# Score masks ahead of the maxima's masks in each pair of rounds

### What does this kernel compute?

```python
# attention a, for all heads
scores = (gt * scores_cross + (1.0 - gt) * scores_conv) * scale
scores = jnp.where(causal[None, None], scores, -jnp.inf)
attn = jax.nn.softmax(scores, axis=-1)
out = jnp.einsum('bhqk,bkhd->bqhd', attn, V).reshape(b, s, H * hd)

# attention b
rel = jnp.arange(seqlen)[:, None] - jnp.arange(seqlen)[None, :]
mask = jnp.where((rel >= 0) & (rel < WINDOW), 0.0, NEG_INF)
scores = jnp.einsum('bhqd,bhkd->bhqk', q, k) * scale + mask
attn = jax.nn.softmax(scores, axis=-1)

# the whole
x = x + attn_a(layernorm(x)); x = x + ffn(layernorm(x))
x = x + attn_b(layernorm(x)); x = x + ffn(layernorm(x))
```

### Which lines change?

The wide masks of the maxima, with their two waits, are moved behind the three masks of the scores; the near mask of the maxima stays last. The order is now: wide scores, near scores, wide maxima, near maxima. Waits go with the masks they guard. The function is used in both attentions.

```diff
                     maxima, scores = ps_scores[1], ps_scores[0]
-                    if live(n):
-                        if r == 0:
-                            pe.wait_ge(a.stack, 4 * n + 4)
-                        if r or later(n):
-                            pe.wait_ge(a.max, 8 * n + 2 * r)
-                        mask_wide(maxima, causal[:], window, 1)
                     if live(b):
                         if u == 0:
                             pe.wait_ge(a.negmax_rows, 16 * HG * (b + 1))
...
                         mask_wide(scores, window_kq[:, 0, :], window_kq, 0)
                         mask_near(scores, window_kq[:, 0, :])
                     if live(n):
+                        if r == 0:
+                            pe.wait_ge(a.stack, 4 * n + 4)
+                        if r or later(n):
+                            pe.wait_ge(a.max, 8 * n + 2 * r)
+                        mask_wide(maxima, causal[:], window, 1)
                         bank_0_read(b, u)
                         mask_near(maxima, causal[:])
```

### What did one profiled run look like?

One profiled execution on the slowest core, in us unless ns is written; L12 is line 12 of the kernel. 1 busy time (PEld: TensorE's weight loads), 2 busy tenths in 40 slices (PEclk: granted clock), 3 DMA queues, 4 the chain that ended last, 5 costly groups with the idle time before them and its releaser, 6 DMA issues.

```text
span 2216.9 us, 53910 instructions
## 1 busy us (share of the span) xinstructions
PE 1871.3 (84%) x18888; PEld 1400.3 (63%) x18888; DVE 1664.7 (75%) x4757; ACT 1183.5 (53%) x2094; POOL 819.1 (37%) x863
## 2 busy tenths in 40 slices
PE   2899999999982999999269999999999739999990
PEld 1555555555552999999135555555555439999990
DVE  4578888888866777777646788888888667777772
ACT  1466666566651666666126655656665426666650
POOL 0002223222234666666500122222222436666565
PEclk9899999999995999999659999999999869999995
DMA  3000000000003677677500000000000047677758
GB/s 106 3 3 16 16 18 18 16 17 18 18 23 115 224 229 234 226 233 234 162 1 4 8 18 18 16 15 17 18 18 18 22 141 233 225 235 228 231 199 232
DMA packets 127732, 212.07 MB, mean 96 GB/s; under 512 B 16456, under 2 KB 97994, under 8 KB 127178
## 3 DMA queue, kind: packets, MB, share of 16 engines
q1 hardware_dynamic: 109898, 172.74, 24.5%
q0 software_dynamic: 17408, 35.95, 4.8%
q10 hardware_dynamic: 256, 1.07, 0.2%
HBM read 167.49 MB, written 42.24 MB: 95 GB/s over the span
## 4 chain that ended last, share of the span: by engine, by line
PE 33%; issue 23%; DVE 21%; POOL 16%; DMA 3%; ACT 2%; SPq 1%; POOLq 0%; DVEq 0%; ACTq 0%
POOL y_by_token L591 11%; DVE negmax L1005 8%; PE ps_scores L1388 6%; PE ps_scores L1379 5%; DVE negmax L1000 5%; PE ps_scores L1424 4%; POOL probs L586 4%; PE ps_scores L1392 3%; PE ps_scores L1432 3%; PE ps_o L1457 3%; PE ps_scores L1480 1%; PE ps_work L1351 1%; PE ps_work L1318 1%; DMA w<-y_by_token 1%; PE ps_work L1325 1%
## 5 line engine op out<-in xcount | busy, mean ns | idle before, releaser
L667 ACT ACTIVATE probs<-ps_scores 128x1536 f32<-128x1536 f32 x256 | 372.1, 1453 | 91.3 <-PE ps_scores L1436 91.3
L591 POOL DMA_INDIRECT y_by_token<-probs,y_row x288 | 339.0, 1177 | 164.7 <-POOL probs L586 117.2
L631 ACT ACTIVATE gelu<-ps_scores,w 128x256 f32<-128x256 f32 x576 | 241.6, 470 | 245.7 <-PE ps_scores L1225 245.7
L884 DVE SCALAR_TENSOR_TENSOR probs<-ps_scores,w,gelu 128x256 f32<-128x256 f32 x576 | 252.3, 480 | 154.0 <-ACT gelu L631 154.0
L1223 PE MATMUL ps_scores<-moe_hi 128*128 128x256 f32 x1152 | 351.2, 305 | 4.0 <-DVE moe_lo L907 4.0
L548 POOL DMA_INDIRECT x_by_slot<-rows,slot_now x256 | 251.1, 981 | 252.5 <-DVE rows L1144 184.8
L1000 DVE TENSOR_REDUCE negmax<-ps_scores 128x4 f32<-128x512 f32 x256 | 176.7, 690 | 205.8 <-PE ps_scores L1432 204.1
L1225 PE MATMUL ps_scores<-moe_hi,moe_lo 128*128 128x256 f32 x1152 | 327.0, 284 | 0.0
L1224 PE MATMUL ps_scores<-moe_lo,moe_hi 128*128 128x256 f32 x1152 | 326.8, 284 | 0.0
L1005 DVE TENSOR_REDUCE negmax<-ps_scores 128x4 f32<-128x1024 f32 x256 | 311.0, 1215 | 0.0
L1234 PE MATMUL ps_scores<-w,probs 128*128 128x128 f32 x2304 | 304.5, 275 | 2.0 <-DVE probs L884 2.0
(11 more groups left out here) (213 smaller groups left out, 4425.7 us busy)
## 6 DMA issues: line engine op xcount, KB each, us to landing
w<-in_experts SPq DMA_DIRECT2D x144, 836.0 KB, 4.3
x_slots<-x_by_slot SPq DMA_DIRECT2D x144, 130.0 KB, 4.4
w<-y_by_token SPq DMA_DIRECT2D x64, 256.0 KB, 4.0
y_by_token<-probs,y_row POOLq DMA_INDIRECT x288, 3.4
qk_stack<-negmaxT SPq DMA_DIRECT2D x256, 8.0 KB
x_by_slot<-rows,slot_now POOLq DMA_INDIRECT x256, 2.4
out<-x SPq DMA_DIRECT2D x4, 1024.0 KB, 9.2
x_by_slot<-in_no_rows ACTq DMA_DIRECT2D x8, 130.0 KB, 3.8
```

What stands on the lines that cost most here:

```text
L591: pool.indirect_dma_start(out=y_by_token, in_=y[:, par, s_, :], in_offset=None, out_offset=bass.IndirectOffsetOnAxis(ap=y_row[:, par, s_:s ...
L631: last = nc.scalar.activation(gelu[:, c, :], ps_gate(c), ACT.Gelu, bias=w[:, par, B_GATE + c:B_GATE + c + 1])
L667: nc.scalar.activation(probs[:, u % 2, :], scores, ACT.Exp).then_inc(a.exp, 1)
L884: last = nc.vector.scalar_tensor_tensor(hid[:, par % 2, c, :], ps_up(c), w[:, par, B_UP + c:B_UP + c + 1], gelu[:, c, :], ALU.add, ALU.mult)
```

### How long did it take before?

| | us |
|---|---|
| median of 3 runs | 2228.64 |
| lowest and highest run | 2225.17, 2233.17 |
| profiled execution, its own time | 2218.69 |
| span of the profiled execution | 2216.9 |
| TensorE (PE) busy | 1871.3 (84%) |
| VectorE (DVE) busy | 1664.7 (75%) |
| ScalarE (ACT) busy | 1183.5 (53%) |
| attention a, about | 60 to 560 |
| attention b, about | 1200 to 1720 |

### What was predicted before the run?

The path was taken to run through VectorE's wide reduction, which releases TensorE's masks and strip matmuls. Gains of 9 and 7 us made 16, taken as 14 for batches giving less: 2214 us, range 2202 to 2227.

### Did it help?

About level: a run takes 0.49% less time than it did.

| | before | with the change |
|---|---|---|
| median, us (7 runs each) | 2227.46 | 2218.72 |
| lowest and highest, us | 2224.33, 2233.17 | 2211.67, 2220.01 |
| ratio of times | | 0.9951, 95% interval 0.9933 to 0.9968 |
| profiled execution, us | 2218.69 | 2219.12 |
| span of the profiled execution, us | 2216.9 | 2217.3 |

What follows compares the result with a forecast made beforehand.

Steps and rivals of the forecast that it cites:

- Round 0 gains the idle time ahead of its masks: Score masks fill TensorE's idle time before the wide reduction ends: 0.35 us a batch gained in first attention, 0.39 in second.
- Round 1 loses: All six masks stand behind the exponential, which ends after the wide reduction: 0.07 us charged in first attention, 0.18 in second.
- In rounds 2 and 3 the order is free: TensorE reaches the masks late there, with both waits over, so the order neither gains nor loses.
- The sum for the second attention: Round 0's gain less round 1's loss over 32 batches: 32 x (0.39 - 0.18) = 7 us.
- The sum for the first attention: Round 0's gain less round 1's loss over 32 batches: 32 x (0.35 - 0.07) = 9 us.
- The way to the other side: Exponential releases later in more rounds, or its delay in round 1 starts an exponential-masks loop: about 2239 us; slower 0.10.

### Why was the prediction right, and where its sizes were off?

Forecast were 2214 us and a faster kernel; measured were 2218.7 us, 8.7 us less than before (ratio 0.9951, interval 0.9933 to 0.9968).

The main cause of the outcome: in round 0 of each batch TensorE stood idle for the end of VectorE's wide reduction while the exponential that the three score masks need was long over. With the score masks first, they fill that time. With the new order in round 0 alone the kernel took 2206.9 us, 20 us less than before, and the batch period of attention b (from one copy of the transposed maxima to the next, once a batch) fell from 19.25 to 18.78 us. The same order in round 1 costs something back: there the exponential ends last, and all six masks now stand behind it. With the new order in round 1 alone attention b's period rose to 19.45 us. The two add up: 19.25 - 0.47 + 0.20 = 18.98, the period with the whole change.

Point by point:

- Round 0 gains the idle time ahead of its masks. This held. Predicted were 0.35 us a batch in the first attention and 0.39 in the second, measured 0.29 and 0.46. In the second attention the sum counted the idle time alone. With no wait the first mask also starts 0.06 us before the recorded end of the matmul ahead of it: from that matmul's start to the mask's it was 0.67 us before and is 0.21 after, 0.46 less. In the first attention the same distance shrinks by as much (from 314.17 to 314.85 before, from 330.29 to 330.50 after: 0.68 and 0.21 us), but a release that the sum had left out for this round takes part of it back: the near mask of the maxima needs bank 0 of its buffer, which ScalarE's copy (L689) still empties. In one batch of the changed kernel that copy ended at 331.29 us and the near mask began at 331.35, 0.39 us after the two wide masks before it had begun; in the same batch the near mask of the scores followed its two wide masks after 0.23 us, so the copy costs 0.16. The prediction took 0.35 of 0.40 us without saying what the rest was; that it came near is in part luck, as both of these terms were left out and they have opposite signs. That the copy caps the gain is read from the rows; no run moved it.
- Round 1 loses. This held, and the sizes too: charged were 0.07 and 0.18 us, measured 0.08 and 0.19. In the second attention the charge equals the distance between two row ends, the exponential at 1405.84 and the wide reduction at 1404.44 + 1.22 = 1405.66. In the first attention these ends differ as much, but there the near mask had been waiting for ScalarE's copy after the exponential, as the prediction said: before, it began at 319.32, 0.05 us after that copy ended (318.58 + 0.69 = 319.27).
- In rounds 2 and 3 the order is free. This held: with these two rounds alone changed the kernel took 2224.3 us (ratio 0.9992, interval 0.9971 to 1.0014), and the periods stood still.
- The sum for the second attention was 32 x (0.39 - 0.18) = 7 us; from its first copy of the transposed maxima to its last it took 8.0 us less. With the change in the second attention alone the kernel took 2218.5 us, 8.7 us less than before.
- The sum for the first attention was 32 x (0.35 - 0.07) = 9 us, and this is the term that was mis-sized. A batch under 18.5 us gained 0.22 us, not 0.28 (18.20 before, 17.98 after). But 9 of 22 batches of before, and 10 of 22 after (from 160 to 600 us), were longer by about 1.5 us, at a lower granted clock in part of the batch, and there the medians are 19.58 and 19.48, a gain of 0.1. With one long batch more, the 22 batches together took 412.7 us before and 410.2 after, 2.5 less. From the first copy of the maxima to the last the first attention even took longer, 576.9 us against 574.6, since one batch near its end took 24.45 us; the windows of the batch before it and of its first 15 us (window, us, busy us of each engine, granted clock, DMA share, GB/s):

```profile
586.60:605.80 19.20, 17.28 (x203) 10.50 (x206) 15.24 (x48) 11.27 (x18) 5.35 (x6) 0.93 0.05 16
605.80:608.80 3.00, 3.00 (x30) 1.47 (x34) 2.24 (x10) 0.68 (x3) 0.15 (x1) 0.59 0.02 6
608.80:620.80 12.00, 12.00 (x98) 6.93 (x94) 6.62 (x18) 5.79 (x8) 3.75 (x4) 0.50 0.08 25
```

From 608.8 to 620.8 us TensorE was granted 0.50, the 1.2 GHz level, busy all the time. Ahead of the fall it had idled 1.22 us for a near reduction (its wait ended at 604.82). In the trace of before the same wait of 1.22 us ended at 606.66, and the batch that followed took 19.74 us, so the wait by itself does not make a batch that long. Whether the change makes such a batch more frequent is not known from one execution; no run was made for it. That the first attention varies without any change is seen from three profiles in which its code has the old effect (before, rounds 2 and 3 changed, the second attention changed): 574.6, 577.6 and 578.0 us from the first copy of the maxima to the last, against 576.9 with the change. The 22 batches took 412.7, 416.0 and 416.0 us in these three, against 410.2. So the first attention's share in the measured 8.7 us stays open within a few microseconds.

- The way to the other side was an exponential that comes last in more rounds than round 1, or a loop through it, at 2239 us. The first did not happen: TensorE's wait for the exponential in the second attention is one a batch (26 times from 1220 to 1720 us, 0.36 us in the one looked at). What there is of the second is round 1's loss, and no more.

Rounds 0 and 1 thus have different last releases, the wide reduction in one and the exponential in the other, and one order for both rounds serves only one of them. The change as made takes the loss of round 1 along; with the change in round 0 alone the kernel is 12 us faster than with all of it by the medians (2206.9 us from 4 runs against 2218.7; the intervals of the two ratios to before, 0.9858 to 0.9924 and 0.9933 to 0.9968, do not meet). The periods account for at most about 9 us of that: 0.20 us a batch in the second attention (18.78 against 18.98) and, in its batches under 18.5 us, 0.11 in the first (17.87 against 17.98), over 31 periods each.

### What carries over to other kernels?

Where one engine's instructions wait for two releases, put first what the earlier release allows, and decide that round by round: read the end of each releaser from the timeline, since the same code in the next round may have them the other way about. After such a change look for the next release on the list (here a copy out of a lent PSUM bank); it can cap the gain. A gain of 8.7 us is no larger than what a single execution varies (the profiled one of before was 9 us below its median), so compare periods of one batch, not spans.

### What did the runs show of the hardware?

TensorE's granted clock changes from batch to batch in the first attention under unchanged code: in the profile before, from 160 to 600 us, the batches at a granted clock of 0.98 or more took 18.1 to 18.3 us and those at 0.91 to 0.94 took 19.2 to 19.7, while the second attention held 19.25 us in nearly every batch. In a batch of the first attention after the change the clock was at its 1.2 GHz level from 306 to 309 us:

```profile
304.00:305.00 1.00, 0.60 (x4) 0.52 (x4) 0.81 (x6) 1.00 (x2) 0.06 (x1) 1.00 0.00 0
305.00:306.00 1.00, 0.61 (x8) 0.50 (x7) 1.00 (x2) 0.97 (x2) 0.66 (x1) 0.99 0.00 0
306.00:307.00 1.00, 1.00 (x12) 0.39 (x15) 0.97 (x3) 0.29 (x2) 0.00 (x0) 0.50 0.00 0
307.00:308.00 1.00, 1.00 (x16) 0.39 (x8) 1.00 (x5) 0.17 (x2) 0.00 (x0) 0.50 0.00 0
308.00:309.00 1.00, 1.00 (x8) 0.56 (x5) 0.76 (x4) 0.17 (x1) 0.00 (x0) 0.50 0.02 8
```

The two stretches ahead of the fall are those in which TensorE waited 0.46 us for a copy and 0.39 us for a near reduction in round 2. But such waits stand in nearly every batch, whether its clock falls or not: from 120 to 560 us there are 24 of the first (11.1 us) and 22 of the second (8.9 us before, 9.0 after), before and after the change alike. Why the clock falls in one batch and not in the next stays open here. So a saving measured on batches at full clock is not the saving of the stage.
